# Fourteen instead of ten w1 row blocks ahead of w3, seven ternary buffers, and a second program behind a branch

## What was changed

NF goes from 10 to 14, with a new list of how many "a" tiles stand between the "w" tiles; SILF grows by eight tiles that lie in the space of the first residual rows. The ternary tiles of the first stage go round seven buffers, the three new ones (QNX) in the space of the last residual rows. One "a" tile and the first half of w1 block 3 are now worked on before the last copies of the transposed rows. Among the heads, VectorE's sum steps go from units 2, 3, 4, 6, 8 to 2, 3, 6, 8, 10, and its norm statistics from units 5 and 10 to 4 and 9. Last, the whole emitter becomes a function that is called twice: the second program (attention with a row maximum) stands behind a branch on a flag that says whether the 128 x 128 reciprocals of the softmax sums lie in bounds; the flag comes from four VectorE instructions and a matmul beside the scale of w2 (block 37). On the inputs here the flag is zero and the branch skips the second program. The diff, without the changed indentation and without the body of the second program:

```diff
-NF = 10
+NF = 14
@@ class Prog
+    def branch(self, flag, tok):
+        for e in self.ENG:
+            self.wait(e, [tok])
+        self.flag = flag
+        self.parts = [self.todo]
+        self.todo = {e: [] for e in self.ENG}
...
     def flush(self, blk):
         def run(eng):
             def body(e):
+                for fn in self.parts[0][eng]:
+                    fn(e)
+                word = e.alloc_register("flag_" + eng)
+                e.reg_load(word, self.flag)
+                with e.If_ne(word, 0):
+                    for fn in self.parts[1][eng]:
+                        fn(e)
                 for fn in self.todo[eng]:
                     fn(e)
@@ tiles
-    s_loc = list(range(8, 17)) + [26, 27, 28] + list(range(17, 25))
+    s_loc = list(range(8, 17)) + [26, 27, 28] + list(range(17, 25)) + list(range(29, 2 * NF + 9))
...
+    QNX = [at("QNX%d" % i, R1 + 53248 + i * 4096, 2048, BF16) for i in range(3)]
@@ stream
     EARLY = [4, 3, 5]
-    LATE = [4, 2, 2, 2, 2, 1, 5]
+    LATE = [4, 2, 2, 2, 1, 1, 1, 0, 0, 0, 5]
...
     def qn_at(k):
-        return k % 4 if k < NF + KEEP else 4 + (k - NF - KEEP) % 4
+        return k % 7 if k < NF + KEEP else 7 + (k - NF - KEEP) % 4
...
         if k < 4:
             qn_free[k] = [t_sc[NU * 4 * (k + 1) - 1]]
+        elif k < 7:
+            qn_free[k] = [x for s in (6, 7) for x in (t_spl[s], t_xb[s])]
@@ heads
     def dve_steps(h):
-        return (2, 3, 4, 6, 8) if h < 14 else (2, 3, 6, 8) if h < 15 else (4, 5)
+        return (2, 3, 6, 8, 10) if h < 14 else (2, 3, 6, 8) if h < 15 else (4, 5)
...
             if not last:
-                if h >= 4 and u in (5, 10):
-                    bnst((h % 4) * 2 + u // 10, h // 4 - 1)
+                if h >= 4 and u in (4, 9):
+                    bnst((h % 4) * 2 + u // 9, h // 4 - 1)
@@ norm's end
     ln_tr(6)
     ln_tr(7)
+    drain(abs_go("act", 1))
+    q3 = quant(3)
+    next(q3)
     ln_out(6)
     ln_out(7)
-    for _ in range(LATE[0] - 2):
+    for _ in range(LATE[0] - 3):
         drain(abs_go("act", 1))
...
-    drain(quant(3))
+    drain(q3)
@@ block 37
+    def in_bounds(b, t):
+        t1 = put("dve", lambda e: e.tensor_scalar(INB[:], RCA[:], IN_LO, None, ALU.is_ge), [t_o15])
+        t1 = put("dve", lambda e: e.scalar_tensor_tensor(INB[:], RCA[:], IN_HI, INB[:],
+                                                         ALU.is_le, ALU.mult), [t1])
+        t1 = put("dve", lambda e: e.reduce_sum(CNT[:], INB[:], AX.X), [t1])
+        t1 = put("pe", lambda e: e.matmul(bank(b, 1, 1), ones128, CNT[:], start=True, stop=True),
+                 [t, t1])
+        t_flag[0] = put("dve", lambda e: e.tensor_scalar(OK[:], psum[0:1, b * 512 + 1:b * 512 + 2],
+                                                         128.0 * 128.0, None, ALU.not_equal), [t1])
...
-            scale_fin(2, scale_mm(2, scale_sum(2), b), b)
+            t = scale_mm(2, scale_sum(2), b)
+            if not general:
+                in_bounds(b, t)
+            scale_fin(2, t, b)
@@ the end
-    p.wait("sp", [out_t[-1]])
+    n_att, t_out, t_flag = emit(False, 0)
+    t_rest = [(n, v) for n, v in p.cnt.items() if v]
+    p.branch(OK[:], t_flag)
+    for e in p.ENG:
+        p.wait(e, t_rest)
+    _, t_out2, _ = emit(True, n_att)
+    p.wait("sp", [t_out2])
+    p.join()
+    p.wait("sp", [t_out], force=True)
```

More of the change, by code:

```diff
@@ L83, in dma, with join @@
         return (name, self.cnt[name])
+    def branch(self, flag, tok):
[4 more added lines that the diff above has]
+        self.todo = {e: [] for e in self.ENG}
+    def join(self):
+        self.parts.append(self.todo)
+        self.todo = {e: [] for e in self.ENG}
     def flush(self, blk):
@@ L190, in _build_nc @@
[L190 to L222, removed]
@@ L239, in _build_nc @@
[L239 to L257, removed]
-            else:
-                t_wt[i], wt_slot[i] = t, s
@@ L364, in _build_nc @@
-    for _ in range(PRE):
-        drain(abs_go("act", 1))
-    t_xr = [dma("pool", XR[s][:], d_xq[s], "xr%d" % s,
-                [t_vend[3] if s < 4 else t_kend[1] if s < 6 else t_vend[1]]) for s in range(8)]
-    q_ready = [[None, None] for _ in range(HH)]
-    def q_mm(h, hf, ec, b):
-        if ec == 0:
-            p.wait("pe", bfree[b] + [t_wq[h]] + (q_free[h] if hf == 0 else []))
-        t = put("pe", lambda e: e.matmul(
-            bank(b), WQ[h % 3][:, ec * 128:(ec + 1) * 128], X[hf][:, ec * 512:(ec + 1) * 512],
-            start=(ec == 0), stop=(ec == NEC - 1)), sig=(ec == NEC - 1))
-        if ec == NEC - 1:
-            q_pe[(h, hf)] = (t, b)
-            if hf == 1:
-                q_done[h] = t
@@ L420, in _build_nc @@
-    t_oall = {}
-    def blk_of(b):
-        i, typ = divmod(b, 2)
-        return i, i + 8 * typ, 1024 - 128 * i
-    def scores(gi):
-        h, u = divmod(gi, NU)
-        s0 = (gi % 2) * 1024
-        p.wait("pe", [t_ex[gi - 2]] if gi >= 2 else bfree[0] + bfree[1] + bfree[2] + bfree[3])
-        p.wait("pe", q_ready[h] + kv_done)
-        for b, off in UNITS[u]:
-            i, kb, n = blk_of(b)
-            for o in range(0, n, 512):
-                m = min(512, n - o)
-                last = (b, off) == UNITS[u][-1] and o + 512 >= n
-                t = put("pe", lambda e, kb=kb, i=i, o=o, m=m, off=off: e.matmul(
-                    psum[:, s0 + off + o:s0 + off + o + m], KT[h // 4][:, kb * 128:(kb + 1) * 128],
-                    QT[h % 3][:, i * 128 + o:i * 128 + o + m], start=True, stop=True), sig=last)
-        t_sc[gi] = t
@@ L536, in _build_nc @@
-    t_scale = [None] * 3
-    qn_free = [[] for _ in range(8)]
-    t_qn = [None] * NWT
-    def qn_at(k):
-        return k % 4 if k < NF + KEEP else 4 + (k - NF - KEEP) % 4
-    def qn(k):
-        return (QNE + QNL)[qn_at(k)]
-    def ternary(dst, src, which, after):
-        t = put("dve", lambda e: e.tensor_scalar(dst, src, col(SM, S_T + which), None, ALU.is_gt),
-                after)
-        return put("dve", lambda e: e.scalar_tensor_tensor(
-            dst, src, col(SM, S_NT + which), dst, ALU.is_lt, ALU.subtract), [t])
@@ L748, in _build_nc, with act_steps, dve_steps, step @@
-    WK_OF = {WT[k]: k for k in range(NWT)}
-    def unit(w, hc, hf):
-        k = WK_OF[(w, hc)]
+                yield
+        def act_steps(h):
+            return (1, 4, 6) if h < 12 else (1, 4, 6, 8) if h < 15 else (2, 4)
+        def dve_steps(h):
+            return (2, 3, 6, 8, 10) if h < 14 else (2, 3, 6, 8) if h < 15 else (4, 5)
+        act_bg, dve_bg = [], []
+        def step(lst, eng):
+            while True:
+                if not lst:
+                    lst.append(abs_go(eng, 2))
+                try:
+                    next(lst[0])
+                    return
+                except StopIteration:
+                    lst.pop(0)
@@ new lines, in ln_stats, with ln_sqrt @@
+        def ln_stats(ss):
+            for s in ss:
+                bnst(s, 3)
+            for s in ss:
+                t_var[s] = put("dve", lambda e, s=s: e.bn_aggr(
+                    col(SM, S_MV + 2 * s, 2),
+                    BNS[:, s * 24:(s + 1) * 24].rearrange("p (c k) -> p c k", k=6)), [t_bn[(s, 3)]])
+        def ln_sqrt(mv0, s, n, after):
+            mv = SM[:, mv0 + 2 * s:mv0 + 2 * (s + n)].rearrange("p (s k) -> p s k", k=2)
+            sd = SM[:, S_STD + s:S_STD + s + n].rearrange("p (s k) -> p s k", k=1)
+            return put("act", lambda e: e.activation(sd, mv[:, :, 1:2], AF.Sqrt, bias=col(CFT, C_EPS)),
+                       after + [t_cf])
@@ new lines, in ln_rstd, with ln_scale @@
+        def ln_rstd(mv0, rstd0, nmr0, s, n, t):
+            mv = SM[:, mv0 + 2 * s:mv0 + 2 * (s + n)].rearrange("p (s k) -> p s k", k=2)
+            sd, rs, nm = [SM[:, c0 + s:c0 + s + n].rearrange("p (s k) -> p s k", k=1)
+                          for c0 in (S_STD, rstd0, nmr0)]
+            t = put("dve", lambda e: e.reciprocal(rs, sd), [t])
+            return put("dve", lambda e: e.scalar_tensor_tensor(
+                nm, mv[:, :, 0:1], -1.0, rs, ALU.mult, ALU.mult), [t])
+        def ln_scale(s):
+            return ln_rstd(S_MV, S_RSTD, S_NMR, s, 4, ln_sqrt(S_MV, s, 4, t_var[s:s + 4]))
@@ new lines, in emit, with ln_bf @@
+        t_var = [None] * 8
+        t_nm = [None] * 8
+        t_tr, t_xb = [[None, None] for _ in range(8)], [None] * 8
+        t_xt = [[None, None] for _ in range(8)]
+        def ln_bf(eng, s):
+            after = [t_nm[s], t_av[NST - 1], t_tr[s - 4][1] if s >= 4 else None]
+            if eng == "act":
+                t_xb[s] = put("act", lambda e: e.activation(
+                    XB[s % 4][:], XR[s][:], AF.Identity, bias=col(SM, S_NMR + s),
+                    scale=col(SM, S_RSTD + s)), after)
+            else:
+                t_xb[s] = put("dve", lambda e: e.tensor_scalar(
+                    XB[s % 4][:], XR[s][:], col(SM, S_MV + 2 * s), col(SM, S_RSTD + s),
+                    ALU.subtract, ALU.mult), after)
@@ new lines, in emit, with ln_tr @@
```

(369 more changed lines are left out.)

980 lines of the change are left out of this document (447 added, 533 removed).

## The computation

```python
def ternary_quant(w):
    s = jnp.mean(jnp.abs(w))
    q = jnp.clip(jnp.round(w / s), -1.0, 1.0) * s
    return w + jax.lax.stop_gradient(q - w)

def ffn(x, w1, w3, w2):
    w1q, w3q, w2q = ternary_quant(w1), ternary_quant(w3), ternary_quant(w2)
    h1 = jnp.einsum('bsd,hd->bsh', x, w1q)
    h3 = jnp.einsum('bsd,hd->bsh', x, w3q)
    return jnp.einsum('bsh,dh->bsd', jax.nn.silu(h1) * h3, w2q)

x = layernorm(x + attention(x))      # 1e-5 under the root
x = layernorm(x + ffn(x, w1, w3, w2))
```

## The kernel as it stood

| what | value |
|---|---|
| median of the runs | 1366.74 us |
| profiled execution: its own time, its span (slowest core) | 1365.59 us, 1363.7 us |
| spans of the 8 cores | 1356.5 to 1363.7 us |
| TensorE matmul busy | 1274.5 us (93%) |
| VectorE busy | 849.6 us (62%) |
| ScalarE busy | 443.9 us (33%) |
| chain that ended last, by engine | PE 76%, DMA 8%, DVE 6%, issue 5%, ACT 4% |

### Its profile

The page is one execution under the profiler, slowest core; times in us unless marked ns, Lnnn a source line. Parts: engine busy times, 40 slices in busy tenths (PEclk is TensorE's granted clock), DMA queues, the critical chain, the costliest instruction groups (busy, mean ns, idle before and its releaser), DMA issues.

```text
span 1363.7 us, 18640 instructions; the slowest of 8 cores (1356.5 to 1363.7 us)
## 1 busy us (share of the span) xinstructions
PE 1274.5 (93%) x6822; PEld 616.8 (45%) x6822; DVE 849.6 (62%) x1211; ACT 443.9 (33%) x545; POOL 79.5 (6%) x150
## 2 busy tenths in 40 slices
PE   4999999998887987999999999999999999999996
PEld 1444555555555433444444444444444444444442
DVE  0222577777776437786767676666794397685853
ACT  0031577777777566013222323231100400000004
POOL 3000000000001001000000000000000010000000
PEclk9999999999998998999999999999999999999998
DMA  9999999999989898857877787776452954444316
GB/s 152 185 256 294 310 292 286 291 281 283 270 251 319 260 346 281 277 201 270 273 264 248 268 265 271 267 242 213 154 190 84 312 211 147 155 155 146 136 73 246
DMA packets 47464, 321.43 MB, mean 236 GB/s; under 512 B 5264, under 2 KB 5520, under 8 KB 11536
## 3 DMA queue, kind: packets, MB, share of 16 engines
q1 hardware_dynamic: 26352, 188.12, 41.4%
q0 software_dynamic: 21024, 132.13, 33.2%
HBM read 324.42 MB, written 16.78 MB: 250 GB/s over the span
## 4 chain that ended last, share of the span: by engine, by line
PE 76%; DMA 8%; DVE 6%; issue 5%; ACT 4%; POOL 1%; ACTq 0%; DVEq 0%; SPq 0%; POOLq 0%
PE ps L758 39%; PE ps L935 21%; PE ps L377 5%; DMA ST<-w_sb 4%; DMA X<-xT 4%; PE ps L333 3%; PE ps L317 3%; ACT PT L451 3%; PE ps L437 3%; DVE ACC L283 2%; PE ps L478 2%; DVE QT L387 1%; ACT ST L280 1%; DVE PT L460 1%; PE ps L645 1%
## 5 line engine op out<-in xcount | busy, mean ns | idle before, releaser
L758 PE MATMUL ps<-XT,QNL 128*128 128x512 bf16 x2272 | 490.7, 379 | 0.0
L758 PEld LDWEIGHTS ps<-XT,QNL 128*128 128x128 bf16 x2272 | 222.3, 98 | 267.8
L935 PE MATMUL ps<-W2Q,G 128*128 128x512 bf16 x1376 | 298.4, 379 | 5.9 <-DVE X L942 4.7
L935 PEld LDWEIGHTS ps<-W2Q,G 128*128 128x128 bf16 x1376 | 134.3, 98 | 169.9 <-issue 9.1
L552 DVE SCALAR_TENSOR_TENSOR QNL<-ST,SM,QNL 128x1024 bf16<-128x1024 f32 x142 | 182.4, 1285 | 15.5 <-DVE QNL L550 0.9
L451 ACT ACTIVATE PT<-ps 128x768 bf16<-128x768 f32 (+3 forms) x176 | 148.6, 866 | 103.1 <-PE ps L437 99.2
L771 ACT ACTIVATE SIL<-ps,SM 128x512 f32<-128x512 f32 x66 | 45.3, 687 | 383.4 <-PE ps L758 362.6
L377 PE MATMUL ps<-X,WQ 128*128 128x512 bf16 x512 | 131.3, 381 | 14.9 <-DVE QT L387 14.2
L780 DVE SCALAR_TENSOR_TENSOR G<-ps,SM,SIL 128x512 bf16<-128x512 f32 x66 | 49.1, 749 | 126.5 <-PE ps L758 123.5
L758 PE MATMUL ps<-XT,QNE 128*128 128x512 bf16 x480 | 108.7, 388 | 9.2 <-DVE QNE L552 6.6
L552 DVE SCALAR_TENSOR_TENSOR W2Q<-W2F,SM,W2Q 128x1024 bf16<-128x1024 f32 x88 | 110.9, 1260 | 9.5 <-DVE W2Q L550 0.5
(11 more groups left out here) (62 smaller groups left out, 719.4 us busy)
## 6 DMA issues: line engine op xcount, KB each, us to landing
ST<-w_sb SPq DMA_DIRECT2D x167, 1024.0 KB, 8.6
W2F<-w_sb POOLq DMA_DIRECT2D x80, 1024.0 KB, 8.0
X<-xT POOLq DMA_DIRECT2D x16, 512.0 KB, 49.9
WQ<-wq_sb POOLq DMA_DIRECT2D x16, 512.0 KB, 11.8
XR<-xq POOLq DMA_DIRECT2D x8, 1024.0 KB, 35.5
x1spill<-XR POOLq DMA_DIRECT2D x8, 1024.0 KB, 16.8
out<-X SPq DMA_DIRECT2D x7, 1024.0 KB, 3.9
W2F<-w_sb POOLq DMA_DIRECT2D x8, 768.0 KB, 6.7
```

The lines of the kernel that those rows point to most:

```text
L758: t = put("pe", lambda e, ec=ec: e.matmul(bank(b), qn(k)[:, ec * 128:(ec + 1) * 128], XT[:, ec * 1024 + hf * 512:ec * 1024 + (hf + 1) * 51 ...
L935: return put("pe", lambda e: e.matmul(bank(t), G[hc][:, t * 128:(t + 1) * 128], W2Q[j % 5][:, hl * 512:(hl + 1) * 512], start=(hc == 0), s ...
```

## On the chip

New time over old: 0.9915, so faster.

The kernel after took 1354.86 us (median of 1354.55, 1354.86 and 1356.24 us), against 1366.74 us before: 11.9 us less, and a ratio of the means of 0.9915, with a 95% interval of 0.9901 to 0.9930.

What follows compares the result with a forecast made beforehand. Between the norm and the switch to w3 the stream of weight tiles, not TensorE, was taken to set the pace; 1366.7 - 9.5 (stream) + 1.5 (heads) + 1.5 (flag and branch) = 1360.2 us, range 1353 to 1367 us.

Steps and rivals of the forecast that it cites:

- More w1 blocks cover the stream: Between norm and w3: four more w1 blocks give TensorE 27.7 us of work against about 12 us of added tile loads.
- The size of that term, 9.5 us: Between norm and w3: of about 13.8 us idle, about 3.5 us stays at the switch; 9 to 10 us saved.
- The heads lose 1.5 us: Among the heads: a shorter wait for Q's copy and later emptying of the output banks cancel, with 1.5 us lost.
- The flag and the branch cost 1.5 us: The flag's matmul and the branch at the kernel's end, partly under the last store, add 1.5 us.

Runs made afterwards that it cites:

- the repeat: The kernel after, unchanged, run once more on the same chip as the kernel with the short branch: 1354.05 us.

## Afterwards

### Why the prediction was right in direction and short in size

The kernel went from 1366.7 to 1354.9 us; 1360.2 us was forecast, so 6.5 us saved where 11.9 us were. The main cause of the gain is the one forecast: work that needs no mean of w3 fills the time in which TensorE had stood still; by itself it brings 10.1 of the 12.2 us by which the stretch between the norm and w2 became shorter. The forecast fell short in two of its terms: it left out the matmul time that goes with the gaps, and it had the heads lose time where they gained.

*More w1 blocks cover the stream: right, and the main cause.* Between the norm and the switch to w3 the weight tiles set the pace, and TensorE stood still until the mean of w3 was known. Four more w1 blocks give it 27.7 us of work that needs no such mean, while the DMA queue gets four tiles more, by the prediction's estimate about 12 us. With the blocks alone and the old buffers the stretch from the norm to w2 fell from 627.8 to 617.7 us, and nothing waited for the sum of w3 any more; with both it fell to 615.6 us. With the new buffers alone it stayed at 626.0 us, and TensorE again stood 6.8 us before the sum of w3 (7.2 us in the kernel before).

*The size of that term, 9.5 us: the idle was right, the clock was left out.* The prediction took the idle between the norm and the switch, 13.8 us, and let about 4 us of it stay, most of it at the switch itself. The stretch from the norm's first copy to the first w2 matmul, on the slowest core before and then on the slowest after:

```profile
418.60:1048.20 629.60, 609.79 (x2886) 279.95 (x2886) 413.79 (x464) 192.12 (x224) 30.14 (x54) 0.98 0.73 248
```

```profile
419.80:1036.50 616.70, 606.47 (x2888) 278.71 (x2888) 414.69 (x468) 191.89 (x224) 30.61 (x54) 0.99 0.72 252
```

Idle is length less PE busy: 19.8 us before, 10.2 us after, 9.6 us less, almost the number forecast. But the same matmuls also took 3.3 us less, 609.8 to 606.5 us, as fewer of them ran at half clock. In the mean of the eight cores TensorE's waits in this stretch fell from 21.0 to 11.5 us, and the time outside them from 606.2 to 603.8 us. The prediction counted gaps and not what the matmuls behind a gap lose. On the slowest cores about half of the 3.3 us lies behind the gaps at the late weight tiles, before and then after:

```profile
482.00:498.00 16.00, 13.53 (x55) 5.50 (x54) 7.97 (x8) 8.39 (x12) 0.00 (x0) 0.89 1.00 347
```

```profile
482.00:498.00 16.00, 14.54 (x68) 6.29 (x67) 11.00 (x12) 7.11 (x9) 0.00 (x0) 1.00 0.99 341
```

At the pace of the second row, 0.21 us each, the 55 matmuls of the first would take 11.8 us and not 13.5 us. This fall of the clock shows in two of the eight cores before and in none after. The switch shows a smaller part; before, the end of the gap and the first w3 matmuls:

```profile
514.00:519.00 5.00, 0.56 (x2) 0.50 (x2) 2.14 (x6) 3.46 (x5) 1.58 (x3) 0.50 0.51 170
519.00:524.00 5.00, 4.45 (x11) 1.59 (x12) 4.79 (x6) 2.00 (x2) 0.53 (x1) 0.52 1.02 323
```

and after:

```profile
528.00:535.00 7.00, 4.80 (x24) 2.33 (x22) 1.88 (x5) 2.90 (x3) 0.00 (x0) 1.00 0.96 380
535.00:542.00 7.00, 6.40 (x22) 2.53 (x23) 6.69 (x8) 4.15 (x6) 1.70 (x3) 0.76 0.60 178
```

Before, TensorE worked 2.0 us in the 7 us ahead of 514 us and the clock stood at 0.50, the lower of its two levels, over the switch and still at 0.52 in the first 5 us of w3: 11 matmuls in 4.45 us, 2.1 us more than at 0.21 us each. After, work ran up to a short gap, the mean clock is 0.76 in 7 us, and the 22 matmuls lose 1.7 us, so these rows give 0.4 us. Before, all eight cores show a lower clock at the switch; after, five do.

*The heads lose 1.5 us: wrong in sign.* The prediction let a shorter wait for the copy of Q and a longer one for the output banks cancel, with 1.5 us lost. The two waits were the ones forecast: a sum taken from in front of the copy of Q shortens one wait, and put at the head's end it delays the emptying of the output banks. In one head of the kernel after, the statistics now stand before the copy of Q, and TensorE waits 0.26 us where it waited 0.79 us; the sum at the end pushes the last bank to 284.69 us (the start of its row and its 0.80 us), and TensorE waits 0.79 us for it. Before, and then after:

```profile
286.36 1.21 DVE L283 TENSOR_REDUCE ACC<-ST 128x1 f32<-128x1024 f32 x1
...
287.49 0.74 DVE L387 TENSOR_SCALAR QT<-ps,CFT 128x512 bf16<-128x512 f32 x1
...
288.37 1.24 PE L377 MATMUL ps<-X,WQ 128*128 128x512 bf16 x5 [0.79 <-DVE QT L387]
```

```profile
280.91 1.21 DVE L319 TENSOR_REDUCE ACC<-ST 128x1 f32<-128x1024 f32 x1
...
283.89 0.80 DVE L536 SCALAR_TENSOR_TENSOR XR<-ps,RCA,XR 128x128 f32<-128x128 f32 x2
...
284.84 0.33 PE L514 MATMUL ps<-VT,PT 128*128 128x129 bf16 x3 [0.79 <-DVE XR L536]
...
288.77 0.69 DVE L547 BATCH_NORM_STATS2 BNS<-XR 128x6 f32<-128x512 f32 x1
...
289.38 0.73 DVE L423 TENSOR_SCALAR QT<-ps,CFT 128x512 bf16<-128x512 f32 x1
...
290.26 1.24 PE L413 MATMUL ps<-X,WQ 128*128 128x512 bf16 x5 [0.26 <-DVE QT L423]
```

Over all heads the first wait gave 10.0 us (14.2 to 4.2), and the second took 9.1 us (1.1 to 10.2): the two cancel but for a gain of 0.9 us. With the old places put back, a core at full clock took 279.4 us for the heads, against 278.3 us. So the step that failed is the size of the second wait against the first: the loss was put above the gain and came out below it. The rest of the median's 1.7 us goes with the clock, which in this execution falls in five of eight cores instead of seven, behind the 1.4 us wait for w1's scale and no longer behind a wait of 2.4 or 1.6 us for the copy of Q; why the other three keep a full clock behind the same wait was not settled.

*The flag and the branch cost 1.5 us: right by the trace, short by the time.* The flag's matmul waits 0.3 us, and the end of the span grew by 1.7 us (1.3 us in the repeat). With only the second program left out the kernel took 1352.4 us, with it 1354.05 us on the same chip, and without the branch as well 1351.4 us on another: 0.9 us at the end and 1.6 us in time for the length skipped, and about 1 us in time for the branch, which the spread of executions does not separate from nothing. That is 2.6 us beside the flag's own work, where 1.5 us were put for both.

*The sum.* The forecast fell short by 5.3 us. In the stage medians the stretch between the norm and w2 gives 2.7 us of it (-12.2 us instead of -9.5), the heads 3.2 us (-1.7 instead of +1.5) and the stretch with w2 0.3 us; the end (+1.7 instead of +1.5) and the first Q matmul, 0.9 us later in that execution, take back about one.

### What to carry to other kernels

When one engine waits for a value that a stream must finish first, count the work that needs no such value against the bytes still to come, and put enough of it ahead; more buffers alone hardly help when the stream is already at its rate (here 1.8 of 12.2 us). Price a gap of TensorE with the slow matmuls that follow it, not by its idle time alone: here 9.5 us less waiting came with 2.4 us less time outside the waits. When a piece of work is moved off one wait, look at what the same engine must deliver at the new place: here 10.0 us won and 9.1 us lost.

### What was not expected of the hardware

The granted clock moved the stage times of single cores by more than one of the changes did. In the kernel after, the heads took 277.9 to 281.3 us on eight cores running the same instructions, and the cores with a full clock over all heads were the short ones. The Trainium skill, "TensorE: Matmul & The Clock Gate", Part 1, says that the array is at 1.2 GHz when it has been idle and that activity lifts it to 2.4 GHz; the switch agrees: in the kernel before the mean clock was 0.50 over the gap ahead of w3 and 1.00 from 524 to 531 us.

A branch that skips a long program made the end of the span 0.9 us longer than one that skips a short one, and the median time 1.6 us, although none of the program ran, and the fetch queue shows 39 packets against 34 with a short one. The Trainium skill, "Runtime: NRT & Kernel Launch", Instruction fetch mechanics, says that a taken branch to a page not yet held makes the engine fetch that page before it goes on; the packets and the longer end (12.3 against 11.4 us) agree with it, but no run here timed the fetch itself.
